# Attention output turned and divided on TensorE and VectorE in place of a trip through memory

**Profile.** How to read it: one execution, slowest core, us unless ns; L and a number is a source line. 1 busy time by engine, 2 the same in 40 slices (tenths; PEclk the granted TensorE clock), 3 DMA queues, 4 the chain that set the end, 5 groups by cost and what they waited for, 6 DMA issues and landing times.

```text
span 190.2 us, 3880 instructions; the slowest of 8 cores (185.5 to 190.2 us)
## 1 busy us (share of the span) xinstructions
PE 166.1 (87%) x1512; PEld 131.7 (69%) x1512; DVE 125.2 (66%) x238; ACT 99.1 (52%) x175; POOL 54.7 (29%) x104
## 2 busy tenths in 40 slices
PE   0489959999999998788999469999999999968993
PEld 0377859987899986565667236656666768967993
DVE  2744783877866465888999545999996046775340
ACT  3458853048584123233766325665869888641840
POOL 1304758962273620251520100010433131004000
PEclk9999996999999999969999957999999999999999
DMA  5996710067022349983478911000100111000101
GB/s 159 185 283 190 273 41 3 0 72 36 3 83 85 103 127 130 176 215 89 118 130 147 153 35 34 15 20 25 60 28 33 29 59 55 31 0 0 55 3 55
DMA packets 15690, 15.87 MB, mean 83 GB/s; under 512 B 1928, under 2 KB 14600, under 8 KB 15672
## 3 DMA queue, kind: packets, MB, share of 16 engines
q1 hardware_dynamic: 14712, 15.13, 32.4%
q0 software_dynamic: 816, 0.49, 3.6%
q10 hardware_dynamic: 144, 0.00, 0.0%
HBM read 12.13 MB, written 3.93 MB: 84 GB/s over the span
## 4 chain that ended last, share of the span: by engine, by line
PE 65%; DVE 10%; ACT 6%; DMA 6%; issue 4%; SPq 4%; POOL 3%; ACTq 0%; DVEq 0%; POOLq 0%
PE ring L749 18%; PE bank L749 12%; PE pv_ps L914 10%; PE bank L895 9%; PE ring L867 9%; DMA hb<-in_b 6%; SPq L407 2%; PE bank L898 2%; ACT g L558 2%; SPq L339 2%; DVE nmax L714 1%; PE ring L871 1%; POOL w L438 1%; DVE xn L643 1%; DVE res L690 1%
## 5 line engine op out<-in xcount | busy, mean ns | idle before, releaser
L599 ACT ACTIVATE behind_h<-bank 128x1024 f32<-128x1024 f32 (+3 forms) x48 | 37.7, 809 | 20.1 <-PE bank L898 14.3
L716 DVE TENSOR_REDUCE pmax<-ring 128x1 f32<-128x512 f32 (+1 forms) x56 | 35.3, 684 | 8.3 <-PE ring L867 6.4
L749 PE MATMUL ring<-xt,w 128*128 128x512 f32 (+1 forms) x192 | 37.2, 352 | 1.5 <-DVE xt L656 1.5
L749 PEld LDWEIGHTS ring<-xt,w 128*128 128x128 f32 x192 | 30.6, 196 | 7.0 <-issue 1.9
L867 PE MATMUL ring<-k_st,q_st 104*128 104x512 bf16 (+1 forms) x96 | 29.4, 358 | 6.3 <-issue 4.1
L661 DVE TENSOR_TENSOR h<-g,h 128x512 fp32r<-128x512 f32 (+1 forms) x32 | 19.2, 612 | 15.2 <-ACT h L548 15.2
L895 PE MATMUL bank<-q_st,k_st 107*128 107x256 bf16 (+3 forms) x192 | 27.1, 251 | 0.0
L749 PE MATMUL bank<-w,h 128*128 128x256 f32 x192 | 25.6, 293 | 0.0
L749 PEld LDWEIGHTS bank<-w,h 128*128 128x128 f32 x192 | 24.8, 199 | 0.5 <-DVE h L661 0.2
L558 ACT ACTIVATE g<-ring,b_sb 128x512 f32<-128x512 f32 (+1 forms) x32 | 18.5, 579 | 6.2 <-PE ring L749 5.1
L895 PEld LDWEIGHTS bank<-q_st,k_st 107*128 107x128 bf16 x192 | 17.4, 100 | 5.9 <-ACT behind_h L599 1.1
(11 more groups left out here) (85 smaller groups left out, 209.0 us busy)
## 6 DMA issues: line engine op xcount, KB each, us to landing
k_parts_d<-k_parts SPq DMA_DIRECT2D x4, 384.0 KB, 2.6
q_st<-q_parts_d SPq DMA_DIRECT2D x12, 96.0 KB, 3.4
k_st<-k_parts_d SPq DMA_DIRECT2D x2, 576.0 KB, 7.6
x<-in_x SPq DMA_DIRECT2D x4, 256.0 KB, 6.3
stage<-in_w1t SPq DMA_DIRECT2D x4, 256.0 KB, 5.6
stage<-in_w2t SPq DMA_DIRECT2D x2, 512.0 KB, 9.7
o_d<-o_sb SPq DMA_DIRECT2D x8, 128.0 KB, 1.7
q_parts_d<-q_parts SPq DMA_DIRECT2D x4, 192.0 KB, 2.5
```

The lines of the kernel that those rows point to most:

```text
L599: nc.scalar.activation(probs[u % PROBS_RING][:, :, 0:w], st_ps[u % 2][:, :, 0:w], ACT.Exp, scale=SCALE).then_inc(exp_done, 1)
L716: nc.vector.tensor_reduce(pmax[:, grp, hs, i - 2, piece], src, axis=AX.X, op=ALU.max).then_inc(max_done, 1)
L749: done = nc.tensor.matmul(out, w(pw), acts(pa), start=first and n == 0, stop=last and n == len(PASSES) - 1)
```

**Starting point.**

| what | before |
|---|---|
| median of 3 runs | 191.33 us (191.17 to 192.37) |
| span of the profiled execution, slowest core | 190.2 us |
| spans of the eight cores | 185.5 to 190.2 us |
| TensorE busy, share of the span | 166.1 us, 87% |
| VectorE | 125.2 us, 66% |
| ScalarE | 99.1 us, 52% |
| GpSimd | 54.7 us, 29% |
| chain that ended last, by engine | PE 65%, DVE 10%, ACT 6%, DMA 6% |

**Reference program.**

```python
x = x + 0.5 * ffn(layernorm(x))      # hidden width 1024, exact gelu, biases
x = x + attention(layernorm(x))      # 16 heads, causal
x = x + 0.5 * ffn(layernorm(x))

# attention
q = concat(split_heads(x @ Wq_sem.T), rope(split_heads(x @ Wq_geo.T)))
k = concat(split_heads(x @ Wk_sem.T), rope(split_heads(x @ Wk_geo.T)))
v = split_heads(x @ Wv.T)
attn = softmax(where(causal, q @ k.T * scale, -inf))
out = (attn @ v) @ Wo.T
```

**Modification.** The store of the head sums and their `gather` go, with the memory tensor. In the new step `divide`, TensorE transposes a stage's sums (two 128x128 tiles) into a ring bank so that queries lie on partitions, and VectorE takes the reciprocals of the denominators and multiplies. In `attention`, TensorE transposes 128 columns of the divided heads back, ScalarE takes the upper part of the result and VectorE the remainder, for both chunks. Both steps take turns in the ring. The order of the steps is a new one throughout; of it the diff shows the parts around the first attention stages and the end.

```diff
...
-    maxima 1 1-2, parts 1 3, maxima 1 3-5, maxima 2 0, scores 0, maxima 2 1-2, scores 1, maxima 2 3, load_keys 1 0,
-    maxima 2 4-5, sums 0, load_queries 1 0, max_rows 1, maxima 3 0, split_max 1, scores 2, maxima 3 1, scores 3,
-    maxima 3 2, load_queries 1 1, maxima 3 3, sums 1-3, maxima 3 4, max_rows 2, maxima 3 5, scores 4, maxima 4 0-1,
-    scores 5, own_rows 0, load_keys 1 1, maxima 4 2-3, scores 6, sums 4, max_rows 3, maxima 4 4, gather 0,
-    split_max 2-3, scores 7, maxima 4 5-6, scores 8, maxima 4 7-8, split_max 4-5, sums 5-7, maxima 4 9, scores 9,
-    maxima 4 10-11, sums 8, maxima 4 12, scores 10, maxima 4 13, scores 11, maxima 5 0-1, scores 12, maxima 5 2,
...
-    scores 34-35, sums 32-33, max_rows 7, scores 36-37, sums 34-35, attention 0 1, gather 4, scores 38, sums 36-37,
-    scores 39-40, project 0, scores 41, sums 38-39, gather 5-6, scores 42, project 1, stats 8, scores 43, sums 40-41,
-    scores 44-45, sums 42-43, norm 8, scores 46, transpose 8, scores 47, sums 44-45, base 8, sums 46-47, up 2 0,
-    attention 1 0, up 2 1-5, attention 1 1, up 2 6-7, down 2 0 0, project 2-3, stats 9, down 2 0 1, down 2 1 0,
-    norm 9, transpose 9, gather 7, store 0, down 2 1 1, up 3 0-7, down 3 0 0-1, down 3 1 0, store 1, down 3 1 1,
-    base 9
...
+    load_keys 0 1, transpose 7, maxima 0 0-1, qkv 1 0, parts 1 0, qkv 1 1, values 1 0, maxima 0 2, qkv 1 2,
+    parts 1 1, maxima 0 3, parts 1 2, maxima 0 4-5, qkv 1 3, values 1 1, split_max 0, maxima 1 0-1, max_rows 0,
+    maxima 1 2-3, parts 1 3, maxima 1 4-5, maxima 2 0-1, scores 0, split_max 1, load_keys 1 0, maxima 2 2-5,
+    load_queries 1 0, scores 1, maxima 3 0, scores 2, maxima 3 1, max_rows 1, scores 3, maxima 3 2-5,
+    load_queries 1 1, maxima 4 0, sums 0, max_rows 2, sums 1, maxima 4 1, sums 2, maxima 4 2, load_keys 1 1,
+    maxima 4 3, sums 3, scores 4, maxima 4 4, scores 5, maxima 4 5, divide 0, scores 6, maxima 4 6-7, scores 7,
+    maxima 4 8, sums 4, maxima 4 9, scores 8, sums 5-6, split_max 2, maxima 4 10, scores 9, maxima 4 11,
...
+    sums 24, scores 26-27, maxima 7 2, sums 25, maxima 7 3, scores 28, maxima 7 4-5, attention 0 1, sums 26,
+    divide 4, max_rows 6, scores 29, maxima 7 6, scores 30, maxima 7 7-8, sums 27, maxima 7 9, scores 31,
+    maxima 7 10, sums 28, scores 32, maxima 7 11, sums 29-31, scores 33, maxima 7 12, scores 34, sums 32,
+    maxima 7 13, scores 35, divide 5, scores 36, sums 33-35, max_rows 7, scores 37-38, attention 1 0,
+    sums 36-37, project 0, split_max 7, scores 39-40, project 1, sums 38-39, stats 8, scores 41-42, sums 40,
+    norm 8, scores 43, sums 41, scores 44, sums 42, scores 45, transpose 8, sums 43, scores 46, store 0,
+    scores 47, sums 44, up 2 0, sums 45-47, divide 6, up 2 1, divide 7, up 2 2-3, attention 1 1, up 2 4-5,
+    project 2-3, stats 9, up 2 6-7, down 2 0 0, norm 9, down 2 0 1, down 2 1 0, transpose 9, down 2 1 1,
+    up 3 0-7, down 3 0 0-1, down 3 1 0-1, base 8-9, store 1
...
     if name == "down":
         return which[0] >= 2 and which[2] == 0
-    return name in ("up", "qkv", "values", "maxima", "max_rows", "project") or (name == "transpose" and which[0] >= 6)
+    return name in ("up", "qkv", "values", "maxima", "max_rows", "divide", "attention", "project") or (name == "transpose" and which[0] >= 6)
 TURNS = [step for step in ORDER if takes_turn(*step)]
...
         q_parts_d = nc.dram_tensor("q_parts_d", (NCH, NPART, H * DH, QH), BF16).ap()
         k_parts_d = nc.dram_tensor("k_parts_d", (NCH, NPART, H * DH, CH), BF16).ap()
-        o_d = nc.dram_tensor("o_d", (len(STAGES), P, QH), F32).ap()
         x1 = sb("x1", [P, TILES, D])
...
             res = sb("res", [P, 2, CH], c=c)
             rot = sb("rot", [P, CH], c=c)
         with ExitStack() as c:
-            num = sb("num", [P, NCH, KT, QH], c=c)
-            den = sb("den", [P, NCH, KT, QH], c=c)
+            heads_q = sb("heads_q", [P, QH // P, D], c=c)
+            rden = sb("rden", [P, 2, QH // P, GH], c=c)
             att = sb("att", [P, 2, KT, OWN], F32R, c)
             x2 = sb("x2", [P, OT, D], c=c)
...
         m_rows = sems("m_rows", len(STAGES))
         st_done, exp_done, pv_done, o_ready = (
             sem(n) for n in ("st_done", "exp_done", "pv_done", "o_ready"))
-        o_stored, o_loaded = sems("o_stored", len(STAGES)), sems("o_loaded", NCH * KT)
-        rden_ready, att_hi, wo_done, own_ready, x2_ready = (
-            sem(n) for n in ("rden_ready", "att_hi", "wo_done", "own_ready", "x2_ready"))
-        att_ready, att_lo = sems("att_ready", NCH * KT), sems("att_lo", NCH)
+        o_turned, rden_ready, divided, att_ps_ready = (sem(n) for n in ("o_turned", "rden_ready", "divided", "att_ps_ready"))
+        att_hi, att_lo, wo_done, own_ready, x2_ready = (
+            sem(n) for n in ("att_hi", "att_lo", "wo_done", "own_ready", "x2_ready"))
         out_ready, out_stored = sem("out_ready"), sem("out_stored")
...
         def nt_ps(s):
             return turn_ps("max_rows", s)[0:NPART * GH * 2, 0:P]
+
+        def o_ps(s):
+
+            return turn_ps("divide", s)[:, 0:QH].rearrange("p (a h w) -> p a h w", h=GH, w=VW)
+
+        def att_ps(c, k):
+            return turn_ps("attention", c, k)[:, 0:QH]
         def wo_ps(a):
             return turn_ps("project", a)[:, 0:D]
...
                 dst = q_st[ROWS_S:ROWS_M, c, GH * grp:GH * (grp + 1), :].rearrange("p h (t q) -> p (h t) q", q=P)
                 sp.dma_start(dst, n_row[:, s % HG, :]).then_inc(m_rows[s], 16)
-            def sums(u):
-                s, j = UNITS[u]
-                if j != last_tile(s):
-                    return
-                sp.wait_ge(o_ready, s + 1)
-                sp.dma_start(o_d[s], o_sb[:, s % 2]).then_inc(o_stored[s], 16)
-
-            def gather(s):
-
-                c, grp = STAGES[s]
-                sp.wait_ge(o_stored[s], 16)
-                if s == 0:
-                    projections_gone(sp)
-                rows = slice(BLK * (grp % 2), BLK * (grp % 2 + 1))
-                for which, dst in enumerate((num, den)):
-                    src = o_d[s].rearrange("(h w r) q -> w h r q", h=GH, w=2)[which]
-                    sp.dma_start(dst[rows, c, grp // 2, :], src).then_inc(o_loaded[KT * c + grp // 2], 16)
-
             def store(c):
                 sp.wait_ge(out_ready, 2 * c + 2)
                 sp.dma_start(out_v[:, 2 * c:2 * c + 2], x2[:, 2 * c:2 * c + 2]).then_inc(out_stored, 16)
...
                 sp.dma_start(dst, src).then_inc(tables_loaded, 16)
             for n in range(W1 + W2 + 1, len(weights)):
                 load_weight(sp, n)
-            does = dict(load_keys=load_keys, load_queries=load_queries, parts=parts, max_rows=max_rows, sums=sums, gather=gather, store=store)
+            does = dict(load_keys=load_keys, load_queries=load_queries, parts=parts, max_rows=max_rows, store=store)
             for name, *which in ORDER:
                 if name in does:
                     does[name](*which)
...
                 pool.wait_ge(part1, 4 * t + i + 1)
                 nc.gpsimd.tensor_tensor(parts_of(i)[:, 2], res[:, i % 2, 0:qkv_width(i)], parts_of(i)[:, 1],
                                         ALU.subtract).then_inc(part2, 1)
-
-            def attention(c, k):
-                if c:
-                    return
-                pool.wait_ge(rden_ready, k + 1)
-                nc.gpsimd.tensor_tensor(num[:, c, k], num[:, c, k], den[:, c, k], ALU.mult).then_inc(att_ready[k], 1)
-                pool.wait_ge(att_hi, k + 1)
-                nc.gpsimd.tensor_tensor(att[:, 1, k, 0:QH], num[:, c, k], att[:, 0, k, 0:QH].bitcast(F32), ALU.subtract
-                                        ).then_inc(att_lo[c], 1)
             def split_max(s):
...
             nc.gpsimd.affine_select(out=ident[:], in_=ident[:], compare_op=ALU.not_equal, fill=1.0,
                                     base=0, pattern=[[-1, P]], channel_multiplier=1).then_inc(consts, 1)
             does = dict(norm=norm, weight=weight, half_bias=half_bias, base=base, constants=constants, mask_rows=mask_rows, own_rows=own_rows,
-                        parts=parts, attention=attention, split_max=split_max)
+                        parts=parts, split_max=split_max)
             for name, *which in ORDER:
                 if name in does:
                     does[name](*which)
...
                 if j == last_tile(s):
                     act.wait_ge(pv_done, u + 1)
                     if s >= 2:
-                        act.wait_ge(o_stored[s - 2], 16)
+                        act.wait_ge(o_turned, s - 1)
                     nc.scalar.activation(o_sb[:, s % 2], pv_ps[:, s % 2], ACT.Copy).then_inc(o_ready, 1)
             def attention(c, k):
-                act.wait_ge(att_ready[KT * c + k], 1)
-                nc.scalar.activation(att[:, 0, k, QH * c:QH * (c + 1)], num[:, c, k], ACT.Copy).then_inc(att_hi, 1)
+                act.wait_ge(att_ps_ready, KT * c + k + 1)
```

(88 more changed lines are left out.)

**Forecast.** TensorE was taken as the bound from 120 to 140 us, with lost time and slow clock before. 191.3 + 2.4 (transposes) - 3.2 (end) - 2.2 (gap and clock) = 188.3 us, range 184.8 to 192.0.

**After the run.** Slower: a run takes 1.0% more time than it did.

The changed kernel took 193.15 us (median of 17 runs, 191.8 to 194.88) against 191.36 us of the kernel before on the same chips; the ratio is 1.0102 (95% interval 1.0076 to 1.0128), so it is slower by 1.0%, and outside the forecast range. Each ratio here is taken over the executions in the chip's faster state alone, so it can differ a little from the quotient of the medians. The profiled execution took 194.88 us on a span of 193.1 us and is the longest of the 17.

The account below looks back on a forecast made before the run.

Parts of the forecast that it names:

- the treatment of the order: Whole step list: the new order moves the last keys' load, helping recover 1.5 us of gap; no cost counted for it.
- 24 transposes, some 20 of them (2.4 us) in the full stretch: Middle of the kernel, where TensorE is always busy: added transposes cost about 2.9 us, of which 2.4 us lengthen it.
- The end gives 3.2 us: Last feed-forward and output projection: of 4.2 us in reciprocal, product and wait for the attention remainder, 3.2 us are gained.
- Gap before the last keys and slow clock, 2.2 us: Before the score maxima: keys load earlier, recovering 1.5 us of the 4.1 us gap and 0.7 us of slow clock.
- VectorE about even in the middle: Middle stages: divides at 0.45 us each plus two subtractions cost VectorE about what two removed 1.74 us reciprocals did.
- The strongest way to the other side: Keys gap and slow clock stay, transposes wait 0.3 us at six stages: 194.0 us; slower by over 1% given 0.13.

**Why the prediction was wrong.**

The main cause: the change was two changes. The transposes and the divide make the kernel faster; the rewritten order of the steps makes it slower by more. With the new path alone, in the order of the kernel before, the kernel took 189.96 us, 0.7% under the kernel before (ratio 0.9933). With the new order on top it took 193.15 us, 1.0% over it (ratio 1.0102). So with the new path in it the order costs 3.2 us, and 188.3 us had been forecast with only a gain counted for it.

**The step that failed** is the treatment of the order. The forecast took from it a shorter wait for the last keys and put no cost against it. Measured in parts:

- The front (all steps before the first score maxima): with that part put back the changed kernel took 191.92 us, 1.2 us less. The second chunk's GELUs take 15.2 us in the new front and 14.6 in the old, in all runs of each kind, and TensorE waits in it for VectorE's lower half of the hidden values, 0.5 to 1.3 us by core of the changed kernel, and never in the old one.
- From the first maxima to unit 17 (a unit is one tile of keys in one stage, 48 in all): with the new order from unit 18 on alone the kernel took 190.96 us (ratio 0.9952); with the new order from the first maxima on it took 191.92 us (1.0033). That is 0.8% by the ratios, of which 0.4 to 0.9 us lie before the first exponential (19.1 to 19.4 us from the first maximum on, against 18.4 to 18.7) and 0.3 to 1.1 us between it and the sixteenth (23.6 to 24.4 us against 23.3).
- The later stages: 0.2% by the ratios (0.9952 against 0.9933), 0.9 us in the traces. From the sixteenth exponential to the last copy of sums TensorE leaves the sums 23 times in place of 15. With nothing but seven such breaks added to the old order, that stretch took 1.4 us longer in the trace (1.0 us in the sums' own intervals, 0.4 us in a new wait), and the kernel 191.87 in place of 189.96 us (1.1 us by the ratios, whose intervals overlap). Putting the batches back into the changed kernel doesn't help, though: with the sums of the changed kernel batched as before, it took 194.17 us, as scores and transposes then waited.

How the loss divides among the three parts is known to about a microsecond, no better: the intervals of the ratios are 0.3 to 0.4% (0.5 to 0.8 us) to either side, and each part is a difference of two of them. Why TensorE holds a lone unit of sums for 0.57 us where one inside a batch takes 0.43 us isn't shown either. Sums use 128x32 tiles of the array, and scores and maxima the whole width. The Trainium skill, "TensorEngine Tiling (Array Packing)", section "Tiling Modes", says that a change of tiling mode drains TensorE. The 0.14 us here agree with it and don't prove it, since the type of the numbers changes at the same places.

**The terms of the sum**, against means of the eight cores:

- *24 transposes, some 20 of them (2.4 us) in the full stretch; slightly low.* In the old order 18 of them held TensorE for 2.9 us up to the last copy of sums, 1.6 of it behind the sixteenth exponential, where the stretch grew by 2.2 us; in the changed kernel the same 18 held it for 3.4 us.
- *The end gives 3.2 us; somewhat too high.* The reciprocal and the wait before the projection did leave the chain: from the last copy of sums to the end the new path took 28.9 us in the old order against 31.3, so 2.4 us. The changed kernel's 27.8 us look better, but 0.9 us of feed-forward matmuls had only moved ahead of that copy.
- *Gap before the last keys and slow clock, 2.2 us; right in size, wrong in how it comes about.* The forecast had the keys come earlier, by 1.5 us of gap. In the changed kernel the gap did fall from 3.4 to 1.4 us, but counted from the first exponential the keys landed only 0.3 us earlier (17.7 against 18.0 us), and TensorE reached the gap 1.6 us later (16.35 against 14.72 us), with four new transposes, one more unit of scores and sums in smaller batches ahead of it. So most of what the gap lost was filled with work. The slow clock gave more than the 0.7 us put down for it: the time at half the clock behind the first exponential fell from 5.5 to 1.3 us, an estimated 2.1 us of work at most. With the new path in the old order it fell to the same 1.3 us and the keys landed 0.6 us earlier, so this term is the path's. Up to the sixteenth exponential that kernel gained 1.7 us, though eight of the new transposes (1.3 us) stand there, and the kernels with the new order gained 0.6 to 1.4 us.
- *VectorE about even in the middle; right.* A divide took 0.20 + 0.29 us.
- *The strongest way to the other side*, 194.0 us by a gap that stays and transposes that wait, came near the measured time by the wrong road. The gap shrank, and the new transposes waited 0.2 us for the divided heads on the slowest core, where 1.8 us of waits had been supposed.

Put together, the sum forecast 3.0 us of gain, most of it by the path, and the path alone gave 1.3 us (0.7%). The sign was right for the path, and the size about double. The sign was wrong for the change, because the new order was read as mere placement of the new steps.

**What to carry to other kernels.**

Where a diff rewrites a list of steps as a whole, time the rest of the change in the old list by itself, and read the old and the new list side by side and price each part that moved, before the first new instruction as well as around it. In a stretch where TensorE never waits, count how often it changes between kinds of work: here a break of the sums cost 0.14 to 0.2 us. When a wait shrinks, look whether what was waited for came earlier or the engine came later: here it was mostly the second. And a batch undone in one place may be what keeps another queue fed, so try a regrouping on the kernel that it is meant for; here it gained 0.9 us in the sums, lost more to new waits, and ended 0.7% slower.

**What the runs showed of the hardware.**

- A reciprocal of 256 numbers a partition took 1744 ns and one of 8 numbers, read from PSUM, 202 ns. By these two it is an estimated 6.2 ns for each further number. A product of 256 took 426 ns. The Trainium skill, "VectorE: DVE Perf Modes", section "First, the fixed hardware budget", says that reciprocals run by an iterated divide with a repeat count of 8. The reciprocal took 4.1 times as long as the product here, which goes the same way.
- The same sums took 0.43 us a unit inside a batch and 0.57 us alone, with no wait in the trace. The way into the sums is longer too: a bf16 mask matmul of 128 columns held TensorE for 0.15 us where sums came next, and for 0.06 us where scores came next.
- In the kernel before, the wait of 2.3 to 5.3 us for the last keys (by core) had 3.4 or 6.8 us at half of the full clock, 1.2 in place of 2.4 GHz, that began within it or less than half a microsecond behind it. With waits of 1.5 to 2.7 us, in the new path with the old order, three of the eight cores had 3.4 us of it and five none, 1.3 in place of 5.5 us in the mean.
